# A vision transformer block on eight cores: first and last pair split by image, own-key bias fused with the row maximum

## The diff under test

Three things are changed at once. The bias of the own key (distance 0) is no longer added in two VectorE operations: GpSimd writes it onto the diagonal of an SBUF tile, two heads ahead, and one VectorE operation a half adds that tile to the scores and takes the row's extreme. The queries are negated so that this extreme is a minimum. The first pair's norm, transposes and query/key products are made image by image; the last pair's finishing, from the inverse of the sums to the output, is made image by image, so the first image's can stand between the units of the second. The tables have five rows where they had four, and all are dealt anew; GpSimd's splitting of `w_fc` moves by a slot, and more PSUM banks join the ring six half units earlier.

```diff
+SELF_BUFS, OWN_AHEAD = 3, 2
-RING, WIDE_RING, WIDE_FROM = (5, 6, 7), (5, 6, 7, 2, 3, 4), 2 * ALL_UNITS + 8
+RING, WIDE_RING, WIDE_FROM = (5, 6, 7), (5, 6, 7, 2, 3, 4), 2 * ALL_UNITS + 2
+BLOCKS = ((0, 0, 4), (1, 0, 4), (2, 0, 4), (3, 0, 2), (3, 2, 2))
+FIRST_BLOCKS = ((0, 0, 2), (0, 2, 2), (1, 0, 4), (2, 0, 4), (3, 0, 4))
 TENSOR = {
...
-    "fc": ((12, 13, 14, 14, 15, 16, 18, 18, 20, 22, 24, 25),
-        (14, 15, 16, 16, 17, 18, 20, 20, 22, 24, 26, 27),
-        (12, 13, 14, 14, 15, 16, 18, 18, 19, 21, 23, 26),
-        (12, 13, 14, 14, 14, 16, 17, 17, 18, 20, 22, 23)),
+    "fc": ((11, 12, 13, 13, 13, 15, 17, 17, 19, 21, 23, 24),
+        (11, 13, 13, 13, 13, 13, 16, 16, 18, 20, 20, 23),
+        (12, 14, 14, 14, 15, 16, 18, 18, 19, 20, 20, 25),
+        (22, 25, 25, 25, 25, 27, 28, 28, 29, 29, 29, 30),
+        (18, 18, 18, 18, 18, 18, 18, 18, 18, 19, 20, 22)),
...
             pool.memset(v[:], 1.0).then_inc(constants_set, 1)
+            pool.memset(own_bias[:], 0.0).then_inc(constants_set, 1)
+            def own_bias_written(n):
+
+                U, e = divmod(n, 2)
+                pair, img, hp = unit(U)
+                if hp == 0 and e == 0:
+                    pool.wait_ge(diff_in, 2 * pair + img + 1)
+                if n >= SELF_BUFS:
+                    pool.wait_ge(max_ready, 2 * (n - SELF_BUFS + 1))
+                of = (2 * hp + e) * NEAR
+                first = n % SELF_BUFS * PT
+                blocks = own_bias[:, first:first + 2 * (TOKENS + HALF)].rearrange("q (i c) -> q i c", i=2)[:, :, 0:HALF]
+                pool.tensor_tensor(blocks, ident[0:HALF, 0:HALF].unsqueeze(1).to_broadcast([HALF, 2, HALF]),
+                                   diff[:, 2 * img:2 * img + 2, of:of + 1].to_broadcast([HALF, 2, HALF]), ALU.mult).then_inc(own_ready, 1)
...
             for H in range(2 * SLOTS):
+                if H + OWN_AHEAD < HEADS_IN_ALL:
+                    own_bias_written(H + OWN_AHEAD)
...
-                        bias=neg_max[:, U % PROB_BUFS, e, half:half + 1],
+                        bias=neg_max[:, U % PROB_BUFS, e, half:half + 1], scale=-1.0,
...
-                nc.vector.tensor_scalar(raw[:, :, 0, :], raw[:, :, 0, :], HD ** -0.5, None, ALU.mult).then_inc(qk_w_split, 1)
+                nc.vector.tensor_scalar(raw[:, :, 0, :], raw[:, :, 0, :], -(HD ** -0.5), None, ALU.mult).then_inc(qk_w_split, 1)
...
-                for i, m in enumerate((2, 1, 0)):
+                for i, m in enumerate((2, 1)):
...
             def row_max(U, e):
 
-                dve.wait_ge(biased, 12 * U + 6 * e + 6)
+                done = 2 * U + e
+                dve.wait_ge(own_ready, done + 1)
                 if U >= PROB_BUFS:
                     dve.wait_ge(probs_ready, 2 * (U - PROB_BUFS) + e + 1)
-                nc.vector.tensor_reduce(neg_max[:, U % PROB_BUFS, e, :],
-                                        at("scores", 2 * U + e)[0:HALF, 0:PT].rearrange("q (i t) -> q i t", i=2), AX.X, ALU.max,
-                                        negate=True).then_inc(max_ready, 1)
+                for half in range(2):
+                    dve.wait_ge(biased, 4 * done + 3 + half)
+                    minus = at("scores", done)[0:HALF, half * TOKENS:(half + 1) * TOKENS]
+                    first = done % SELF_BUFS * PT + half * TOKENS
+                    nc.vector.tensor_tensor_reduce(out=minus, in0=minus, in1=own_bias[:, first:first + TOKENS], scale=1.0, scalar=3.0e38,
+                                                   op0=ALU.add, op1=ALU.min,
+                                                   accum_out=neg_max[:, U % PROB_BUFS, e, half:half + 1]).then_inc(max_ready, 1)
...
-            def first_product(to, j):
-
-                return channels(to[:, 0:PT], lambda part, c: w_fc[:, part, c, j * 128:(j + 1) * 128], lambda n: x2t[:, n, :], False)
+            def first_product(to, f, j):
+
+                return channels(to[:, columns_of(f)], lambda part, c: w_fc[:, part, c, j * 128:(j + 1) * 128],
+                                lambda n: x2t[:, n, columns_of(f)], False)
```

More of the change, by code:

```diff
@@ L82 @@
         (22, 24, 26, 27, 27, 28, 29, 30, 32, 32, 32, 34),
[1 row of a table removed]
-        ()),
[L85 to L89, removed]
[1 row of a table added]
+        (),
+        ()),
+    "last": ((),
+        (),
+        (),
+        (24, 24, 31, 31, 32, 32, 33, 35, 35, 35, 37, 37, 37, 37),
+        (25, 25, 26, 26, 27, 27, 28, 29, 31, 31, 33, 33, 33, 33)),
@@ L107 @@
+    "shared": ((11, 11), (11, 11), (12, 12), (18, 18), (11, 11)),
+    "logits": ((12,), (12,), (13,), (19,), (12,)),
+    "combt": ((18,), (18,), (19,), (22,), (15,)),
[5 rows of a table added]
+    "norm1": ((NEVER,), (NEVER,), (10,), (7,), (4,)),
+    "v": ((NEVER, 32), (22, 30), (21, 29), (18, 28)),
+    "xt": ((NEVER, NEVER), (2, 2), (12, 12), (7, 7), (7, 7)),
+    "qk": ((NEVER, 0, 1), (3, 7, 7), (17, 18, 20), (18, 19, 21), (17, 19, 21)),
+    "tok": ((NEVER, NEVER), (2, 7), (-14, -11), (-21, -14)),
 }
 VECTOR = {
-    "inv": ((0,), (0,), (0,), (0,)),
@@ L123 @@
+    "last": ((), (), (), (42,), (35,)),
 }
 POOL = {
[5 rows of a table removed]
-    "squares": ((14, 14, 16, 16, 16, 18, 20, 20, 22, 24, 26, 26),
[3 rows of a table removed]
-    "shared": ((11, 11), (11, 15), (8, 8), (8, 8)),
-    "norm1": ((NEVER,), (10,), (4,), (4,)),
-    "tok": ((NEVER, NEVER), (3, 7), (-12, -10), (-20, -16)),
[6 rows of a table added]
+    "squares": ((18, 18, 18, 18, 18, 18, 18, 19, 21, 23, 24, 26),
[4 rows of a table added]
+    "shared": ((14, 14), (14, 15), (15, 15), (21, 21), (14, 14)),
+    "norm1": ((NEVER,), (NEVER,), (9,), (4,), (3,)),
+    "tok": ((NEVER, NEVER), (2, 6), (-12, -9), (-17, -12)),
@@ L167, in unit, with pair_of, tiles_of, tile_numbers @@
     return U // UNITS, U % UNITS // (HEADS // 2), U % (HEADS // 2)
+def pair_of(f):
+    return BLOCKS[f][0]
+def tiles_of(f):
+    return slice(BLOCKS[f][1], BLOCKS[f][1] + BLOCKS[f][2])
+def tile_numbers(f):
+    return range(BLOCKS[f][1], BLOCKS[f][1] + BLOCKS[f][2])
+def columns_of(f):
+    return slice(BLOCKS[f][1] * HALF, (BLOCKS[f][1] + BLOCKS[f][2]) * HALF)
+def image_of(f, b):
+    return BLOCKS[f][1] // 2 + b
+def done_units(f):
+    return UNITS * pair_of(f) + UNITS // 2 * (BLOCKS[f][1] + BLOCKS[f][2]) // 2
+def first_pair_of(r):
+    return FIRST_BLOCKS[r][0]
+def first_tiles_of(r):
+    return slice(FIRST_BLOCKS[r][1], FIRST_BLOCKS[r][1] + FIRST_BLOCKS[r][2])
+def first_numbers(r):
+    return range(FIRST_BLOCKS[r][1], FIRST_BLOCKS[r][1] + FIRST_BLOCKS[r][2])
+def first_columns_of(r):
+    return slice(FIRST_BLOCKS[r][1] * HALF, (FIRST_BLOCKS[r][1] + FIRST_BLOCKS[r][2]) * HALF)
+def first_block_of(pair, img):
+    return pair + 1 if pair else img
+def base_of(kind, p):
+    if kind in FINISHING:
+        return 2 * done_units(p)
+    if kind in ("norm1", "xt", "qk"):
+        return 2 * UNITS * max(first_pair_of(p) - 1, 0)
+    return 2 * UNITS * (p - 1)
 def due(plan, kind, H):
-    ahead = 1 if kind in FINISHING else -1
-    return [(p, n) for p, row in enumerate(plan[kind]) for n, at in enumerate(row) if at + 2 * UNITS * (p + ahead) == H]
+    return [(p, n) for p, row in enumerate(plan[kind]) for n, at in enumerate(row)
+            if at + base_of(kind, p) == H]
 def chunk(n):
@@ L504, in load_gates, with store @@
                 if f:
-                    gates_used(sp, f - 1)
+                    gates_used(sp, min(f, WHOLE) - 1)
+                cols = columns_of(f)
                 def rows_from(e, rows):
-                    return comb_t[e:128:EXPERTS, :].unsqueeze(1).to_broadcast([COPIES, rows // COPIES, PT])
+                    return comb_t[e:128:EXPERTS, cols].unsqueeze(1).to_broadcast([COPIES, rows // COPIES, PT // TILES * BLOCKS[f][2]])
                 for n in range(EXPERTS // 2):
                     e, i = 2 * n, 3 * n
[L513 to L524, removed]
-                load_gates(f)
-                if f:
-                    store(f - 1)
-            store(PAIRS - 1)
+                    sp.dma_start(gates(i)[:, cols], rows_from(e, 128)).then_inc(gates_in[n], 16)
+                    sp.dma_start(gates(i + 1)[0:64, cols], rows_from(e, 64)).then_inc(gates_in[n], 16)
+                    sp.dma_start(gates(i + 1)[64:128, cols], rows_from(e + 1, 64)).then_inc(gates_in[n], 16)
+                    sp.dma_start(gates(i + 2)[:, cols], rows_from(e + 1, 128)).then_inc(gates_in[n], 16)
+            def store(q, b):
+                sp.wait_ge(y_in, PASSES * q + (b + 1 if q == PAIRS - 1 else PASSES - 1 + b))
+                sp.dma_start(out[q, 2 * b:2 * b + 2].rearrange("i q c -> q i c"), y[:, 2 * b:2 * b + 2, :]).then_inc(y_stored, 16)
+            for f in range(len(BLOCKS)):
+                load_gates(f)
+                if 1 <= f <= WHOLE:
+                    store(f - 1, 0)
+                    store(f - 1, 1)
+            store(PAIRS - 1, 0)
+            store(PAIRS - 1, 1)
             sp.wait_ge(y_stored, 2 * 16 * PAIRS)
@@ L590, in _ @@
```

(122 more changed lines are left out.)

204 lines of the change are left out of this document (108 added, 96 removed), and 40 rows, old and new, of tables (POOL, SCALAR, TENSOR, VECTOR).

## What the kernel has to compute

```python
h = patchify(images) @ W.T + b                       # 196 tokens of 192 channels an image
def attn(x):                                         # x is layernorm(h)
    q, k, v = split(x @ qkv_w.T); q = q * scale      # 12 heads of 16
    attn = einsum('bhid,bhjd->bhij', q, k)
    lookup = einsum('bhid,dm->bhim', q, rpe_w)
    bias = take_along_axis(lookup, rp_bucket, axis=3)   # bucket by distance; the key at distance 0 has its own
    out = einsum('bhij,bhjd->bhid', softmax(attn + bias), v)
    return out @ proj_w.T + proj_b
def ffn(x):                                          # x is layernorm(h)
    shared = square(relu(x @ w_fc_sh)) @ w_proj_sh
    s = sigmoid(x @ router_w.T)                      # 8 experts, the best 2 by s + balance_bias
    combine = normalised s of the two, zero elsewhere
    return shared + sum_e combine[e] * (square(relu(x @ w1[e])) @ w2[e])
h = h + attn(layernorm(h)); h = h + ffn(layernorm(h))
```

## Baseline

| | before |
|---|---|
| runs | 383.54, 388.21, 383.58 us, median 383.58 |
| profiled execution, its own time | 383.97 us |
| its span, slowest core | 382.2 us (cores 375.6 to 382.2) |
| granted TensorE clock, mean of each core | 0.932 to 0.955 |
| PE busy | 336.9 us, 88% |
| PE weight loads | 294.1 us, 77% |
| DVE busy | 287.6 us, 75% |
| ACT busy | 208.8 us, 55% |
| POOL busy | 111.3 us, 29% |
| chain of waits by engine | PE 53%, DVE 25%, ACT 10%, issue 5%, DMA 3%, POOL 2% |

### One profiled run, no edit

How to read it: one execution, slowest core, us unless ns; L and a number is a source line. 1 busy time by engine, 2 the same in 40 slices (tenths; PEclk the granted TensorE clock), 3 DMA queues, 4 the chain that set the end, 5 groups by cost and what they waited for, 6 DMA issues and landing times.

```text
span 382.2 us, 7645 instructions; the slowest of 8 cores (375.6 to 382.2 us)
## 1 busy us (share of the span) xinstructions
PE 336.9 (88%) x2558; PEld 294.1 (77%) x2558; DVE 287.6 (75%) x978; ACT 208.8 (55%) x688; POOL 111.3 (29%) x138
## 2 busy tenths in 40 slices
PE   6949597888988797999999879999997999998796
PEld 3848586776777585888998759889985879987696
DVE  0176998897999999899899999987899952433321
ACT  1033567677867776876657678755676671052000
POOL 1020023130130232393210235740123098121800
PEclk9979989678999789999999999999999699999899
DMA  7994212010000000740000008300000390003901
GB/s 181 284 263 158 64 40 88 19 46 3 0 3 2 0 3 1 160 96 0 3 0 2 3 7 197 83 3 2 3 1 2 80 207 0 3 0 75 209 2 33
DMA packets 13608, 22.20 MB, mean 58 GB/s; under 512 B 2362, under 2 KB 10556, under 8 KB 13312
## 3 DMA queue, kind: packets, MB, share of 16 engines
q1 hardware_dynamic: 13568, 21.70, 22.7%
HBM read 10.86 MB, written 1.20 MB: 32 GB/s over the span
## 4 chain that ended last, share of the span: by engine, by line
PE 53%; DVE 25%; ACT 10%; issue 5%; DMA 3%; POOL 2%; SPq 1%; DVEq 0%; ACTq 0%; POOLq 0%
PE bank L1101 15%; DVE bank L887 11%; PE bank L1265 10%; PE bank L1170 6%; PE bank L1110 5%; PE bank L1281 4%; PE bank L1209 4%; ACT probs L678 4%; DVE neg_max L897 4%; PE bank L1186 4%; PE bank L1158 3%; ACT xn L628 3%; DMA x<-in_x 2%; DVE stats L821 1%; POOL rstd L545 1%
## 5 line engine op out<-in xcount | busy, mean ns | idle before, releaser
L887 DVE SCALAR_TENSOR_TENSOR bank<-masks,diff,bank 98x140 f32<-98x140 uint8 (+2 forms) x576 | 150.5, 337 | 1.3 <-PE bank L1158 0.9
L678 ACT ACTIVATE probs<-bank,neg_max 98x196 f32<-98x196 f32 x192 | 80.2, 428 | 44.0 <-DVE neg_max L897 43.8
L1101 PE MATMUL bank<-x2t,w_fc 128*128 128x392 f32 x280 | 63.4, 370 | 2.7 <-DVE hid L987 2.7
L1265 PE MATMUL bank<-w_out,hid 128*98 128x192 f32 x336 | 59.4, 327 | 0.6 <-DVE o L906 0.6
L1170 PE MATMUL bank<-ident,probs 98*98 98x98 f32 x384 | 53.5, 265 | 7.2 <-ACT probs_t L696 6.6
L1101 PEld LDWEIGHTS bank<-x2t,w_fc 128*128 128x128 f32 x280 | 52.0, 203 | 6.3 <-issue 3.1
L897 DVE TENSOR_REDUCE neg_max<-bank 98x2 f32<-98x392 f32 x96 | 54.4, 567 | 3.3
L1265 PEld LDWEIGHTS bank<-w_out,hid 128*98 128x98 f32 x336 | 53.4, 165 | 1.9 <-DVE o L906 1.2
L696 ACT COPY probs_t<-bank 98x392 f32<-98x392 f32 x96 | 47.2, 492 | 13.5 <-PE bank L1170 13.5
L1170 PEld LDWEIGHTS bank<-ident,probs 98*98 98x98 f32 x384 | 38.2, 133 | 17.3 <-ACT probs_t L696 9.4
L1158 PE MATMUL bank<-k,queries 32*98 32x196 f32 x384 | 30.0, 274 | 18.5 <-ACT probs L678 18.1
(11 more groups left out here) (100 smaller groups left out, 381.3 us busy)
## 6 DMA issues: line engine op xcount, KB each, us to landing
late_gates<-comb_t SPq DMA_DIRECT2D x28, 196.0 KB, 3.3
x<-in_x SPq DMA_DIRECT2D x16, 294.0 KB, 3.6
late_gates<-comb_t SPq DMA_DIRECT2D x24, 98.0 KB, 3.1
hid<-in_w_fc SPq DMA_DIRECT2D x1, 1792.0 KB, 9.9
w_out<-in_w_out SPq DMA_DIRECT2D x1, 1344.0 KB
out<-x SPq DMA_DIRECT2D x8, 147.0 KB
w_tok<-comb_t SPq DMA_DIRECT2D x4, 196.0 KB, 2.8
w_tok<-comb_t SPq DMA_DIRECT2D x8, 98.0 KB, 2.6
```

Source lines behind the costliest of these rows:

```text
L678: last = nc.scalar.activation(probs[:, U % PROB_BUFS, e, half, :], scores[0:HALF, half * TOKENS:(half + 1) * TOKENS], ACT.Exp, bias=neg_ma ...
L887: nc.vector.scalar_tensor_tensor(out=sc, in0=masks[:, half, m, lo:hi], scalar=diff[:, 2 * img + half, of:of + 1], in1=sc, op0=ALU.mult, op ...
L1101: last = nc.tensor.matmul(out_ap, left[0:rows], right[0:rows], start=i == 0, stop=i == len(terms) - 1)
L1265: last = nc.tensor.matmul(to[0:HALF, second * C:(second + 1) * C], tile[:, t * HALF:(t + 1) * HALF], weights, start=i == 0, stop=i == len( ...
```

## Expected

VectorE and TensorE were taken to limit in turns, with TensorE's work as the floor. Sum: 383.6 - 10 - 5 - 2 + 3 = 370 us, put at 368 for a higher granted clock, range 358 to 380.

## On the chip

Change in run time: -0.79%.

The kernel with the change takes 381.87 us (median of 20 runs, 380.71 to 384.98) against 384.55 us for the kernel before (20 runs). The ratio is 0.9921, with a 95% interval of 0.9895 to 0.9947: faster by 0.8%, 2.7 us by the medians, where 15.6 us was forecast. In a few runs the cores of one die show a lower granted clock and the time is longer; such runs are in the ranges given here and left out of the ratios.

A forecast was written before the change was run, and what follows sets the result against it.

The forecast's parts named there:

- TensorE is busy 336.9 of 382.2 us: Whole span: TensorE's own work is the floor, so better overlap can return at most 45 us.
- The fused form frees 0.4 us of VectorE a head: Attention heads: 0.80 us of fused operations replace 1.20 us, on 96 heads 38 us less of VectorE.
- The estimate of 400 ns: Fused operation over 196 elements: put at 400 ns, between 318 for a 98-wide operation and 566 for a 392-wide reduction.
- That relief is worth 10 us of time: Attention: VectorE's relief counts only where it sets TensorE's pace; 10 us from stretches idling 12 and 4 us and their neighbours.
- Finishing the last pair by image hides some 5 us: Last pair: half its finishing goes under the other image's attention, and alternating halves hide some 5 us of waits.
- Preparing the first image alone brings the first scores 2 us forward: Kernel start: preparing the first image alone makes the first scores come about 2 us sooner.
- Halving the products' width costs 3 us of TensorE: Last pair's first products, twice as many and half as wide: 3 us lost, the first pair's included.
- the 18 ns of the prediction: Half-wide products: about 140 each lose 18 ns, since 185 ns is below a weight load's 203.
- its 185 ns: Half-wide product on TensorE: 370 ns for 392 columns becomes 185, below the 203 ns of a weight load.
- GpSimd gets 43 us onto a queue with room: GpSimd: 96 writes of 196 elements, some 0.45 us each, 43 us in all, on a queue with room.
- The strongest way to the other side: Fused operation near 700 ns or held up by GpSimd's writes: heads cost VectorE more, time about 395 us.
- the 395 that the prediction gave: Kernel time, about 395 us, if the fused operation runs near 700 ns or waits for GpSimd's writes.

## Review

### Why the prediction was wrong

The forecast was 368 us, 15.6 below the 383.6 of before; measured was 381.87 against 384.55. The direction was right and the size was not.

**Main cause.** The new tables make GpSimd square seven and eight tiles in a row at the moment when VectorE comes to two routing operations with both inputs in SBUF. VectorE's operation of 0.19 us took 6.84 us, that of 0.69 us took 6.26 us. TensorE idled 4.3 and 3.0 us behind them (on one core the first of these in two parts, 2.8 and 1.0) and ran at a granted clock of 0.50 for some microseconds after, on every core. With the two table rows moved behind the routing and nothing else changed, the kernel took 373.3 us: 8.6 us less by the medians, 7.4 by the ratios to the kernel before, and 2.7% faster than that instead of 0.8%. Of the 13 us between forecast and result this is the larger part. The other 5 us stay open: without the fused form, but with the split and the new tables, the kernel took 388.86 us, 5 us more than before, which points to a cost of the new tables that no run took apart. One more hold remained in both kernels, a cast on VectorE of 2.88 us beside four squares with 2.2 us of TensorE's idle time behind it; it was not tried without.

Point by point:

- *TensorE is busy 336.9 of 382.2 us, so its work is the floor and 45 us of idle time is all to be had.* Right as a frame. Of 43.3 us idle (mean of the cores) the change recovered 6.5, and 12.2 with the two stalls gone.
- *The fused form frees 0.4 us of VectorE a head, 38 us in all.* Nearly right: in the stretches compared, 2.09 us a head became 1.66. Over the span, with the two stalls gone, VectorE was busy 256.7 us with the fused form and 288.5 without, 31.8 us. The estimate of 400 ns for the pass over 196 elements was measured as 385; behind each pass stands a read of the accumulator (140 ns, part of it overlapped), which the prediction did not have.
- *That relief is worth 10 us of time.* Too small. Undoing the fused form, with the two stalls out of the way and tables dealt for it, cost 15.6 us. It reaches TensorE twice: in the mean of the cores without it 38.5 us idle instead of 31.0, and 345.6 us busy instead of 334.7 for nearly the same work (322.6 and 321.3 at full clock), since the granted clock was lower (0.932 against 0.959 in the mean of the cores).
- *Finishing the last pair by image hides some 5 us.* About right: the kernel without the two stalls took 4.1 us more, by the ratios, when the last pair was finished as a whole.
- *Preparing the first image alone brings the first scores 2 us forward.* The first maximum ended 4.4 us earlier (33.6 to 29.2). What that is worth at the end was not tried alone.
- *Halving the products' width costs 3 us of TensorE.* Near: its work at full clock rose by 4.2 us, and finishing the last pair whole gave back 2.5. The prediction halved the 370 ns of one 392-wide product, but such products overlap: in the changed kernel TensorE was busy 46.0 us for 210 of them, 219 ns each, and 17.6 us for 140 of the 196-wide ones, 126 ns each. That is 16 ns more than half. So the 18 ns of the prediction came out near by luck: its 185 ns stand for 126. Whether the weight load sets the limit, as it took, was not tested.
- *GpSimd gets 43 us onto a queue with room.* This is the step that failed. The writes took 50 us and GpSimd had the room, but the sum set no price on it. It left out what a run of GpSimd's work does to VectorE, 7.4 to 8.6 us, and it had no term for the new table rows of the squares. The whole diff had both facts: eight equal entries, 17, beside the routing at 14, 15, 16 and 17.
- *The strongest way to the other side: a fused operation near 700 ns, or one held up by GpSimd's writes.* The first did not come. The second came where it wasn't looked for. In the changed kernel VectorE waited 2.9 us for the tile; with the fused form put into the old tables it waited 32.6 us, and that kernel took 394.8 us. That this is close to the 395 that the prediction gave is luck, since it worked out no wait. In the changed kernel, with the new tables, the wait is all but gone.

On the contention itself: the Trainium skill, "SBUF — State Buffer", section "Who interferes with whom", says that a VectorE instruction with two SBUF inputs contends with a GpSimd instruction that reads SBUF, and that the order of issue decides which of the two blocks. The traces agree on this: the two-input operation took 6.84 us beside the squares, and those with one input in PSUM kept their 0.62 us beside nine squares. The Trainium skill, same page, section "Summary: rules for kernel authors", says that the second one to issue blocks "until the first finishes". By that one would expect VectorE to wait for the one instruction that was under way, a tile write of 0.51 us. The measurement differs, and it decides: VectorE waited for that write and for the eight squares behind it.

Could it have been foreseen? The kernel before had the same routing operation at 0.75 us at its longest against 0.19, beside one square of 0.84 us, with the squares spread over the half units. That outlier was the hint.

### What to carry to other kernels

When work moves to GpSimd or is dealt anew for it, ask what VectorE does in the same half unit: an operation with both inputs in SBUF, and here a cast with one, can be held for a whole unbroken run of GpSimd instructions, and if it stands in front of the critical maximum, so is everything else. Look in the trace after for a cheap operation whose longest duration is many times its median; two rows of a table were worth 7 to 9 us here. And a step that is handed to an in-order queue makes everything ahead of it in that queue critical, so its tables have to be dealt again with it: in the old tables the fused form alone made the kernel 11 us slower.

### What was not expected of the hardware

- VectorE's blocked operation did not get in between two of GpSimd's back-to-back instructions: 6.84 us beside one tile write and eight squares, 6.26 us beside one write and seven, 2.85 us beside one write and three.
- The operations of VectorE with a PSUM operand were not slowed by such a run of squares (0.62, 0.63 and 1.11 us beside nine).
- A cast with a single input in SBUF was held too: 2.88 us beside four squares, 0.18 us in the median. A reciprocal within SBUF was not (0.18 us).
- The idle time of 3 us was followed by 5 us at a granted clock of 0.50, in which TensorE was busy all the time and did 22 matmuls; the kernel without the stall did 50, a smaller share of them wide, in the same 5 us. Part of a stall's cost came after it.
